# A decoder of two layers on one core: the second context's keys and values made inside the experts, and norms moved among the units

**Profiler page.** One profiled execution on the slowest core, in us unless ns is written; L12 is line 12 of the kernel. 1 busy time (PEld: TensorE's weight loads), 2 busy tenths in 40 slices (PEclk: granted clock), 3 DMA queues, 4 the chain that ended last, 5 costly groups with the idle time before them and its releaser, 6 DMA issues.

```text
span 1977.5 us, 36578 instructions
## 1 busy us (share of the span) xinstructions
PE 1766.0 (89%) x11648; PEld 1584.3 (80%) x11648; DVE 1102.2 (56%) x3117; ACT 1307.1 (66%) x4205; POOL 1069.7 (54%) x1187
## 2 busy tenths in 40 slices
PE   3599999359999999999979975899999999999798
PEld 1388888249999999999868762788888888888798
DVE  1477777646666666667755541455555555565322
ACT  1277777258888878887743322688888888888321
POOL 2433334389989888988821102544444454455364
PEclk9699999679999999999989987899999999999899
DMA  3000001110000000000000001000000000000000
GB/s 109 22 17 17 17 23 33 45 32 17 17 23 13 17 23 17 17 13 17 12 9 27 27 9 55 4 11 11 8 11 11 8 11 14 13 19 13 4 22 22
DMA packets 28384, 40.23 MB, mean 20 GB/s; under 512 B 4770, under 2 KB 18338, under 8 KB 27940
## 3 DMA queue, kind: packets, MB, share of 16 engines
q1 hardware_dynamic: 28196, 37.90, 6.5%
HBM read 33.69 MB, written 4.19 MB: 19 GB/s over the span
## 4 chain that ended last, share of the span: by engine, by line
PE 61%; ACT 15%; issue 7%; DVE 6%; POOL 4%; DMA 1%; POOLq 0%; SPq 0%; ACTq 0%; DVEq 0%
PE pS L965 3%; ACT pA L1584 3%; PE pF L511 3%; PE pF L513 3%; PE pF L512 3%; PE pA L513 3%; PE pA L511 3%; PE pA L512 3%; PE pF L698 3%; PE pS L677 3%; PE pA L956 3%; PE pA L957 3%; PE pA L958 3%; PE pO L984 2%; ACT x_P L1610 2%
## 5 line engine op out<-in xcount | busy, mean ns | idle before, releaser
L511 PE MATMUL pA<-Wh,XTh 128*128 128x512 f32 (+1 forms) x512 | 223.2, 436 | 6.6 <-DVE x_tk L1720 3.6
L1323 POOL TENSOR_TENSOR f_sw<-f_sw,f_sin 128x512 f32<-128x512 f32 x128 | 179.7, 1404 | 49.5 <-ACT f_sw L1076 49.5
L513 PE MATMUL pA<-Wh,XTl 128*128 128x512 f32 (+1 forms) x512 | 190.0, 371 | 0.0
L512 PE MATMUL pA<-Wl,XTh 128*128 128x512 f32 (+1 forms) x512 | 189.1, 369 | 0.0
L1076 ACT ACTIVATE f_sw<-pA 64x512 f32<-64x512 f32 x256 | 151.8, 593 | 33.4 <-PE pA L958 29.4
L1326 POOL TENSOR_TENSOR f_sw<-f_sw,f_RB 128x512 f32<-128x512 f32 x128 | 167.6, 1309 | 10.0
L956 PE MATMUL pA<-XTh,Wh 128*128 128x256 f32 x512 | 162.7, 318 | 10.9 <-DMA wg<-in_w_gate 10.0
L1610 ACT ACTIVATE x_P<-x_P,x_nm 128x192 f32<-128x192 f32 (+1 forms) x256 | 127.8, 504 | 34.4 <-DVE x_nm L1732 34.4
L506 POOL TENSOR_TENSOR Wl<-RAW,Wh 128x256 fp32r<-128x256 f32 (+3 forms) x64 | 60.8, 951 | 161.8 <-ACT Wh L499 161.8
L957 PE MATMUL pA<-XTl,Wh 128*128 128x256 f32 x512 | 144.9, 283 | 0.0
L958 PE MATMUL pA<-XTh,Wl 128*128 128x256 f32 x512 | 144.8, 283 | 0.0
(11 more groups left out here) (269 smaller groups left out, 6110.8 us busy)
## 6 DMA issues: line engine op xcount, KB each, us to landing
RAW<-in_w_f SPq DMA_DIRECT2D x32, 256.0 KB, 2.6
RAW<-in_w_x SPq DMA_DIRECT2D x32, 160.0 KB, 2.2
RAW<-in_w_x SPq DMA_DIRECT2D x32, 128.0 KB, 2.0
RAW<-in_w_ff SPq DMA_DIRECT2D x8, 288.0 KB, 2.7
R<-in_x SPq DMA_DIRECT2D x4, 512.0 KB, 5.7
x_spill<-R SPq DMA_DIRECT2D x1, 2048.0 KB, 7.5
RAW<-in_w_moe SPq DMA_DIRECT2D x8, 256.0 KB, 2.6
moe_xs<-x_spill SPq DMA_DIRECT2D x8, 256.0 KB, 3.0
```

The source lines that it names most:

```text
L511: e.matmul(o, ah, bh, start=first, stop=False)
L512: e.matmul(o, ah, bl, start=False, stop=False)
L513: return e.matmul(o, al, bh, start=False, stop=last)
L1323: e.tensor_tensor(y, y, bc(sind[:, :], 1, 2), ALU.mult).then_inc(q["swm"], 1)
```

**Timings so far.**

| | before |
|---|---|
| median of three runs | 1979.54 us (1977.9 to 1979.58) |
| the profiled execution's own time | 1979.25 us |
| its span in the profile | 1977.5 us |
| TensorE busy | 1766.0 us, 89% of the span |
| ScalarE busy | 1307.1 us, 66% |
| VectorE busy | 1102.2 us, 56% |
| GpSimd busy | 1069.7 us, 54% |
| mean granted TensorE clock | 0.95 of full speed |

**Computes.**

```python
x = x + tanh(g_xattn[0]) * xattn0(layernorm(x), ctx)       # 16 query heads, 4 heads of keys and values
x = x + tanh(g_ffn[0])   * block0(layernorm(x))            # self attention, then a mixture of experts
x = x + tanh(g_xattn[1]) * xattn1(layernorm(x), ctx)       # self attention over [context, x]
x = x + tanh(g_ffn[1])   * ffn1(layernorm(x))

def block0(hidden):
    h = hidden + attention(ln(hidden, ln1))
    t = ln(h, ln2)
    comb = top2_softmax(softmax(t @ w_gate))               # 4 experts
    out = sum_e comb[e] * (gelu(t @ we1[e] + be1[e]) @ we2[e] + be2[e])
    return h + out

def xattn1(x, h_ctx_kv):
    q, k, v = x @ wq, x @ wk, x @ wv
    k_ctx, v_ctx = h_ctx_kv @ wk_ctx, h_ctx_kv @ wv_ctx    # the second context
    q, k, k_ctx = rms_norm(q, q_norm_w), rms_norm(k, k_norm_w), rms_norm(k_ctx, k_norm_w)
    q, k = rope(q), rope(k)
    ...                                                    # softmax over [k_ctx, k], causal for k
    return out @ wo
```

**Change tried.** Four things are done. The phase of the second context is gone: its loads, products, norm and transposes are put between the units of the experts, on bank `pO`, and ScalarE now sums the squares. The tables of the second cross attention are loaded in the experts and scaled there by GpSimd. In the experts the norm's transposes use bank `pF` alone, and ScalarE's `norm_high` of a batch stands behind a later unit. In self attention the embedded norm's transposes and logits stand one unit later and in other places of the unit, with ScalarE's part cut in two. The low half of the experts' second bias, made ahead of the first phase before, is now made at the start of the experts.

```diff
 # first phase: b2, b2h, row, one, b2s and ones are gone from here (the same code now stands in experts)
-                e.activation(ones[:, :], one[:, :], ACT.Copy)
-                e.activation(b2h[:, :], b2[:, :], ACT.Copy).then_inc(s_b2h, 1)
...
 # self attention, turns of bank pT
-                turns += [("p", i, 0)] + [("gate", i - 27)] * (i >= 27) + [("p", i, 1), ("p", i, 2)]
-                turns += [("norm", i - 26)] * (i >= 26) + [("p", i, 3)]
-            turns += [("gate", 5), ("norm", 6), ("gate", 6), ("norm", 7), ("gate", 7)]
+                late = [i - 27] * (i >= 27)
+                turns += [("p", i, 0)] + [("norm", b) for b in late] + [("p", i, 1), ("p", i, 2)]
+                turns += [("gate", b) for b in late] + [("p", i, 3)]
+            turns += [(x, b) for b in (5, 6, 7) for x in ("norm", "gate")]
 # self attention, TensorE
                     if one:
                         proj(j, 3)
+                    if i >= 27:
+                        norm_tr(i - 27)
                     attend(i, 0)
-                    if i >= 27:
-                        logits(i - 27)
                     p_tr(i, 1)
...
                     if two:
                         proj(k, 1)
-                    if i >= 26:
-                        norm_tr(i - 26)
+                    if i >= 27:
+                        logits(i - 27)
                     p_tr(i, 3)
...
+                norm_tr(5)
                 out_proj(NI - 1, 0)
 # self attention, ScalarE: norm_ev keeps the affine part, the copy to XTh is norm_high
                     o_ev(i, 0)
                     if i >= 27:
-                        logits_ev(i - 27)
+                        norm_ev(i - 27)
                     p_ev(i, 1)
...
                     exp(i, 3)
+                    if i >= 27:
+                        norm_high(i - 27)
...
                         swapped(k, 1)
-                    if i >= 26:
-                        norm_ev(i - 26)
+                    if i >= 27:
+                        logits_ev(i - 27)
                     p_ev(i, 3)
 # self attention, VectorE
                     soft(i, 2)
-                    if i >= 27:
-                        norm_low(i - 27)
                     w_high(i)
...
+                    if one:
+                        take(j, 5)
+                        soft(j, 0)
                     if i >= 26:
                         norm_rows(i - 26)
                     if one:
-                        take(j, 5)
-                        soft(j, 0)
                         recip(j, 0)
...
                         take(k, 1)
+                    if i >= 27:
+                        norm_low(i - 27)
+                    if i >= 25:
+                        e.wait_ge(q["acc"], i)
+                        norm.stats(e, i - 25)
                     if one:
                         recip(j, 1)
                     if two:
                         take(k, 2)
                     o_low(i, 3)
-                    if i >= 25:
-                        e.wait_ge(q["acc"], i)
-                        norm.stats(e, i - 25)
 # experts, SyncE: ahead of its loop the loads of be2, of the context (ctxT, Wk, Wv, kn) and of the tables
 # experts, TensorE
+                def context_k(x):
+                    e.wait_ge(q["ctx"], 64)
+                    e.wait_ge(q["ckb"], x)
+                    for k in range(KD):
+                        ins = e.matmul(pO[:, :], cT[:, k, x * P:(x + 1) * P], wkv[:, 0, k, :],
+                                       start=(k == 0), stop=(k == KD - 1))
+                    ins.then_inc(q["ck"], 1)
+                def context_t(x):       # 4 transposes of kb to pO, after ckn and cte
+                def context_v(x):       # as context_k with wkv[:, 1], after cte 4 and cve
...
                 def norm_tr(b):
-                    e.wait_ge(q["nlo"], pos(b - 1))
-                    norm.turn(e, b, turned(b)).then_inc(q["ntr"], 1)
+                    e.wait_ge(q["nlo"], b)
+                    norm.turn(e, b, pF[:, :]).then_inc(q["ntr"], 1)
...
                     if c + 3 < NU:
                         up(c + 3)
                     down(c)
+                    if 2 <= c < 6:
+                        context_k(c - 2)
+                    if 8 <= c < 12:
+                        context_t(c - 8)
+                    if 13 <= c < 21 and c % 2:
+                        context_v((c - 13) // 2)
                     if c % E == 2 and c > E:
                         norm_tr(c // E - 1)
 # experts, ScalarE
+                def context_squares(x):
+                    e.wait_ge(q["ckb"], x + 1)
+                    e.wait_ge(q["table"], 4)
+                    e.wait_ge(q["csq"], x)
+                    for h in range(NKV):
+                        ins = e.activation(wrow[:, h, :], kb[:, x, h * HD:(h + 1) * HD], ACT.Square,
+                                           accum_out=ss[:, x, h:h + 1])
+                    ins.then_inc(q["csq"], 1)
+                def context_t_ev(x):    # pO to KT, scaled by kn
+                def context_v_ev(x):    # pO to VC, four copies
...
-                    if c % E == 2 and c > E:
-                        norm_high(c // E - 1)
+                    if 6 <= c < 10:
+                        context_squares(c - 6)
+                    if 12 <= c < 16:
+                        context_t_ev(c - 12)
+                    if 17 <= c < 25 and c % 2:
+                        context_v_ev((c - 17) // 2)
+                    if c % E == 2 and c > 2 * E:
+                        norm_high(c // E - 2)
+                norm_high(B - 2)
                 norm_high(B - 1)
 # experts, VectorE (norm_low keeps its place behind the unit with c % E == 3)
                     low(c)
                     if c:
                         combine(c - 1)
+                    if 3 <= c < 7:
+                        context_copy(c - 3)
+                    if 7 <= c < 11:
+                        context_norm(c - 7)
 # experts, GpSimd: the tables ahead of its loop, and behind the second step of it
+                    if i == 1:
+                        for x in range(4):
+                            context_inverse(x)
 # second cross attention: no loads of tables; ScalarE begins with an Exp of one column
-                e.wait_ge(q["const"], 64)
-                for j, (o, a, w) in enumerate(((cosk, cosT, 2), (sink, sinT, 3), (cosT, cosT, 0),
-                                               (sinT, sinT, 1))):
-                    e.tensor_tensor(o[:, :, :], a[:, :, :], bc(wrow[:, w, :], 1, T), ALU.mult
-                                    ).then_inc(q["table"], 1)
-                    e.wait_ge(q["table"], j + 1)
+                e.activation(unused[:, :], mhalf[:, 0:1], ACT.Exp)
 # the phase between is gone
-                context1 = context("c1", tmp, d["x1_Wk"], d["x1_Wv"], KT1, kn, VC=VC1)
```

More of the change, by code:

```diff
@@ L161, in build @@
         before = sb("before", [P, E, E])
-        until_experts = ExitStack()
-        b2s = sb("b2s", [2, E * D], F32R, until_experts)
-        ones = sb("ones", [2, P], F32R, until_experts)
         def init_sp(sp):
@@ L534, in cross_attention_0 @@
             mask = sb("x0_mask", [P, T, SC], F32, x0)
[L535 to L539, removed]
+            s_c, s_w, s_m = (sem(f"x0_{x}") for x in ("c", "wq", "moe"))
             def pre_sp(e):
@@ L547, in pre_sp @@
                 e.dma_start(be1[:, :], d["be1"]).then_inc(s_m, 16)
-                e.dma_start(b2[:, :], d["be2"].partition_broadcast(2)).then_inc(s_m, 16)
                 e.dma_start(before[:, :, :].rearrange("p e n -> p (e n)"),
                             d["earlier"].partition_broadcast(P)).then_inc(s_m, 16)
[L552 to L556, removed]
             def pre_dve(e):
                 e.wait_ge(s_c, 80)
+                e.wait_ge(s_m, 32)
                 e.tensor_tensor(wcol[:, 2:3], wcol[:, 0:1], wcol[:, 1:2], ALU.mult).then_inc(s_w, 1)
-                e.wait_ge(s_b2h, 1)
-                e.scalar_tensor_tensor(b2s[:, :], b2h[:, :].bitcast(F32), row[:, 0:1], b2[:, :],
-                                       ALU.mult, ALU.add)
             def pre_act(e):
-                e.wait_ge(s_m, 48)
-                e.wait_ge(s_row, 2)
-                e.activation(ones[:, :], one[:, :], ACT.Copy)
-                e.activation(b2h[:, :], b2[:, :], ACT.Copy).then_inc(s_b2h, 1)
+                e.wait_ge(s_m, 32)
                 e.wait_ge(s_w, 1)
@@ L854, in cross_attention_0 @@
             close_phase(name)
-            return Phase(pre_sp, pre_pool, pre_act, pre_dve, None), first, norm, Phase(sp, pool, act, dve, pe)
+            return Phase(pre_sp, None, pre_act, pre_dve, None), first, norm, Phase(sp, pool, act, dve, pe)
         pre0, context0, n0, cross0 = cross_attention_0()
@@ L1120, in norm_ev, with norm_high @@
                     ins.then_inc(q["te"], 1)
-                    e.wait_ge(q["te"], c + 1)
+                def norm_high(b):
+                    e.wait_ge(q["te"], place["norm", b] + 1)
```

(139 more changed lines are left out.)

**Effect.** New time over old: 0.9688, so faster.

The changed kernel takes 1916.12 us (median of four runs, 1914.16 to 1918.19) against 1978.72 us: a ratio of 0.9688 with a 95% interval of 0.967 to 0.9707, some 63 us less, and 0.9 us below the low end of the forecast range.

What follows compares the result with a forecast made beforehand. TensorE was taken to set the pace in the experts, which receive the context's products. The terms, 1979.5 - 42.1 - 2.5 + 17.5 - 12 - 6, gave about 1934 us; predicted was 1932 us, between 1917 and 1948.

Steps and rivals of the forecast that it cites:

- self attention: Self attention: units with embedded norms fall from 21.3 to about 20 us, some five times; 7 us saved, 1 us lost at the end.
- the context's work there: Experts: the second context's products come back at TensorE's pace, about 16.5 us at full clock plus 1 us for waits.
- this step: Second context: all its 42.1 us go, with about 2.5 of the following 7.3 us; 17.5 us come back inside the experts.
- The experts' norm: Experts: TensorE's 2.7 us standstill before the next down product, about seven times, shrinks to about 1 us; 12 us saved.
- The fear that VectorE's low part of the norm would now hold up TensorE: Experts: VectorE's low part keeps its place and now waits for ScalarE's later high part; about 1 us a batch left.
- The one way that the forecast named to end slower: Experts: low-norm stalls of TensorE over 6 us more in each of eight batches, nothing won elsewhere; about 2,001 us, chance 0.02.

**Why the kernel became 63 us faster, and where the forecast fell short.**

The forecast was 1932 us, between 1917 and 1948 (its terms add up to 1934; nothing is said for the 2 us between); measured were 1916.12 us. Each gain that it named was there. It missed mainly on the size of one term, self attention: 6 us were put down, 15.5 us came. It also left out one small gain.

**The main cause: a phase that stood alone was taken off the path.** Between the last instruction of the experts' norm and the first rotation of queries lay 49.36 us, with the second context (40.7 us) and the load of the tables in them; 6.29 us are left. The forecast took 44.6 us off here, the two traces say 43.1; no run moved the context alone. The products came back inside the experts. There TensorE is busy without a gap between 1060 and 1150 us, so they cost what they take: with the eight products of keys and values made twice, the kernel took 1931.15 us, 15.0 us more, for 13.8 us of extra products (eight of 1.72 us). For the context's work there, with some waits, the forecast had put 17.5 us. On the chain of the changed kernel the eight products take 1.72 us each and the four sets of transposes 0.44 us each, 15.5 us together. So this step was right, its price 2 us too high. The move pays because the phase alone needed 40.7 us for those 15.5 us: in the 42.1 us of its window TensorE was busy for 22.26 us, at a granted clock of 0.74. Taking 43.1 us off and putting 15.5 us back makes some 28 of the 63 us, more than any other part of the change.

**The experts' norm: the right outcome from a wrong reading.** The forecast took the 2.7 us between the transposes of the norm and the next product of `down` as a wait, seven times, and left 1 us of each: 12 us off. Put into the kernel before by itself, the later copy on ScalarE took off 14.8 us (1962.07 against 1976.86 us; by the interval of the ratio 10 to 23 us), 13.3 us of them within the experts by the traces. But TensorE's own list shows another make-up. In the kernel before:

```profile
1107.27 0.60 PE L382 MATMUL pO<-ident,n_xn 128*128 128x128 f32 x4
1107.62 0.36 PE L1983 MATMUL pT<-XTh,Wh 128*128 128x256 f32 x1
...
1109.02 0.28 PE L1985 MATMUL pT<-XTh,Wl 128*128 128x256 f32 x1
1110.61 0.38 PE L1995 MATMUL pS<-b2s,ones 2*128 2x256 f32 x1 [1.31 <-DVE moe_hl L2084]
```

The products of `up` for a later unit fill half of the 2.7 us; the wait is the 1.31 us in brackets. The chain of waits does not show them, since it follows what ended last and leaves out work beside it. The wait was half as long as read, but all of it went (a batch of 17.32 us takes 15.94 us), the last batch, where nothing was left to overlap, lost 4.9 us (16.21 to 11.31 us), and the clock no longer fell in the middle of the phase. Before, it had, behind such a wait:

```profile
1090.00:1092.00 2.00, 0.69 (x6) 0.46 (x4) 0.94 (x2) 1.94 (x6) 0.00 (x0) 1.00 0.01 4
1092.00:1094.00 2.00, 2.00 (x13) 1.62 (x13) 1.73 (x4) 1.97 (x6) 0.00 (x0) 1.00 0.00 0
1094.00:1096.00 2.00, 2.00 (x12) 2.00 (x11) 1.38 (x3) 0.99 (x3) 0.00 (x0) 0.50 0.03 8
```

That batch took 18.66 us. In the experts of the changed kernel a stretch of 139 us has a mean clock of 0.99. The Trainium skill, "TensorE: Matmul & The Clock Gate", Part 1, says that the throttled state is the default and that activity releases it; the fall to 0.50 behind 2 us in which TensorE was busy for 0.69 us agrees. A wait alone does not decide it: of the eight waits for a low half, five, all as long as this one, were followed by no fall.

The fear that VectorE's low part of the norm would now hold up TensorE was half right. VectorE waits there, 15.2 us in five batches, but TensorE's `up` products run three units ahead, and it waits for a low half for 1.1 us in the whole of the experts. The one way that the forecast named to end slower, over 6 us more of such waits in each of eight batches with nothing won in self attention, was also set too far off: without the gains of the norm and of self attention its terms leave 1952.4 us, so 3.4 us more in each batch would have done.

**Self attention: the term that was mis-sized.** The forecast had units of about 20 us, 7 us saved in five of them, and 1 us lost at the end: 6 us. The traces show 15.5 us, and with self attention put back the changed kernel took 1929.78 us, 13.7 us more. Two parts of the step failed. A unit with norms came down to 19.12 us, in all of which TensorE is busy, and not to about 20 us. The 19.71 us for which TensorE was busy in such a unit before was no floor. And the gain went on through the last units and the tail: the last three intervals lost 2.11, 2.38 and 1.78 us, 6.3 us in all, where the forecast had a loss. Nearly all of the 2.38 us is the clock, as these windows of before and after show:

```profile
1001.47:1016.90 15.43, 12.46 (x67) 11.29 (x68) 7.71 (x31) 10.11 (x31) 0.90 (x2) 0.78 0.00 1
```

```profile
989.96:1003.01 13.05, 10.83 (x77) 9.35 (x76) 7.51 (x31) 10.19 (x32) 1.13 (x2) 1.00 0.00 1
```

With self attention put back in the changed kernel this interval ran at 1.00 and took 13.12 us; there the fall came in the next one, which took 11.82 us at a clock of 0.72 in place of 9.76 us at 1.00. So the old tail lost time to a fall in either kernel, and the new one had none up to the last addition.

Why all 2.2 us of a unit went was settled only in part by single edits. In the kernel before, two things stood in the unit's way. VectorE made the norm's rows (`f_RB`) ahead of the next unit's values, and they took 2.32 us:

```profile
953.72 2.32 DVE L374 TENSOR_SCALAR f_RB<-R,mv,rstd 128x256 f32<-128x256 f32 x2
955.97 0.68 DVE L1201 TENSOR_TENSOR f_V<-pA,f_bv 128x512 f32<-128x512 f32 x1
```

And ScalarE made the norm's affine part and its high copy in one piece ahead of the last probabilities, for which TensorE waited 1.54 us at the last attend of the unit:

```profile
961.78 1.02 ACT L1118 ACTIVATE f_RB<-pT,lnp 128x256 f32<-128x256 f32 x2
962.84 0.63 ACT L1122 ACTIVATE XTh<-f_RB 128x512 fp32r<-128x512 f32 x1
963.37 0.47 ACT L1091 ACTIVATE f_PT<-pT 128x384 f32<-128x384 f32 x1
```

```profile
963.90 0.70 PE L984 MATMUL pO<-f_PT,f_V 128*128 128x256 f32 x2 [1.54 <-ACT f_PT L1091]
```

With only VectorE's order changed (the values taken ahead of the rows) a unit took 20.77 us, with only the other places changed 20.29 us, with both 19.12 us, with neither 21.31 us. Neither is the cause alone. What holds the unit up after one edit alone is read from the chains and was not tested: in the first case ScalarE's affine part and VectorE's low part, in the second GpSimd's rotations. Which of the moves among those other places (the transposes a unit later, ScalarE's part cut in two, the logits, VectorE's low part and statistics) does how much was not tried.

**What the forecast left out.** From the first rotation of queries on, the second cross attention became 4.1 us shorter although its work there hardly changed. 2.7 us of this lie in its first unit. Before, TensorE was busy for 1.85 of 4 us at the end of the tables' load and scaling, and then ran at half clock from 1240 to 1244 us, and again from 1260 to 1264 us; now the granted clock is 0.91 and 1.00 where the first of these falls had 0.67 and 0.50. The clock as the reason is read from the traces and was not tested by a run.

Together: 43.1 us of context and tables, 15.5 us of self attention, 4.1 us in the second cross attention, and experts that hold the context's work and take 153.4 us as against 153.5 us before, because the late norm gave back about as much (140.2 us with it alone).

**What to carry to other kernels.**

A small phase between two barriers can cost two to three times its work on the engine that sets the pace; inside a neighbour that this engine already filled it cost its products and no more here. Before a gap in the chain of waits is counted as a wait, read that engine's own timeline over it, since the chain skips work beside it. And where a unit is longer than its busiest engine's work, forecast as well the case in which it shrinks all the way to that work, since making two changes together gave 2.2 us where one alone gave 0.5 and the other 1.0.

**What was not expected of the hardware.**

The same two instructions of VectorE, which normalise 128 x 256 numbers each from SBUF to SBUF, took 2.32 us in the kernel before, where GpSimd's rotations ran beside them, and 0.73 us with VectorE's order alone changed, where GpSimd stood idle at that time:

```profile
956.96 0.73 DVE L371 TENSOR_SCALAR f_RB<-R,mv,rstd 128x256 f32<-128x256 f32 x2
```

GpSimd was idle for 3.06 us ahead of 959.36 us in that trace. In the changed kernel both are seen within one such pair: the first instruction, at 949.91 us beside a rotation, took 1170 ns, and the second, at 951.00 us with GpSimd idle, 403 ns. The Trainium skill, "SBUF — State Buffer", section "Who interferes with whom", says that VectorE and GpSimd share a pair of ports, that `tensor_scalar` can take it in its two-port modes, and that whoever comes second waits for the whole instruction of the other. The durations would fit that; whether this instruction ran in such a mode no run here shows.
